# A fused attention and feed-forward block on eight cores: its list of steps laid in a new order

## What was changed

No function but `schedule()` is changed. It holds the same steps, each once; their order is new, and with it the banks that they get. The X of pair 7 stood in three blocks of 2, 4 and 2, the first inside P of pair 5; they now stand in two blocks of 4, the first right behind seven of the eight P of pair 5. The other pairs' X keep their blocks (one of 8 for pair 0, two of 4 for pairs 1 to 6). `move`, `load`, `split`, `K_again`, the low parts and the table loads have moved by several places throughout. The two diffs that follow are the part around pairs 5 to 7, the start of cross attention and the end.

```diff
@@ pairs 5 to 7
-    do(("Y", 4), ("Q", 7), ("K", 7, 1), ("add", 5, 7), ("move", 6), ("Q_low", 7), ("K_again", 7, 1), ("P", 5, 0), ("P", 5, 1), ("load", "qk", 11))
-    do(("X", 7, 0), ("X", 7, 1), ("P", 5, 2), ("P", 5, 3), ("P", 5, 4), ("P", 5, 5), ("P", 5, 6), ("P", 5, 7), ("split", "ca_wv", 1), ("K_low", 7, 1))
-
-    do(("S", 6, 0), ("X", 7, 2), ("X", 7, 3), ("X", 7, 4), ("X", 7, 5), ("recip", 5), ("S", 6, 1), ("load", "w2"), ("S", 6, 2), ("S", 6, 3))
-    do(("D", 5), ("normalise", 5), ("X", 7, 6), ("X", 7, 7), ("S", 6, 4), ("S", 6, 5), ("S", 6, 6), ("S", 6, 7), ("columns", 7), ("add", 6, 5))
+    do(("columns", 6), ("add", 5, 7), ("Y", 4), ("K", 7, 1), ("K_again", 7, 0), ("Q_low", 7), ("move", 6), ("K_low", 7, 1), ("P", 5, 0), ("P", 5, 1))
+    do(("P", 5, 2), ("P", 5, 3), ("P", 5, 4), ("P", 5, 5), ("P", 5, 6), ("split", "ca_wv", 1), ("X", 7, 0), ("X", 7, 1), ("X", 7, 2), ("X", 7, 3))
+
+    do(("S", 6, 0), ("K_again", 7, 1), ("S", 6, 1), ("P", 5, 7), ("D", 5), ("S", 6, 2), ("load", "qk", 11), ("recip", 5), ("load", "w2"))
+    do(("normalise", 5), ("S", 6, 3), ("S", 6, 4), ("X", 7, 4), ("X", 7, 5), ("X", 7, 6), ("X", 7, 7), ("S", 6, 5), ("load", "o", 10), ("S", 6, 6))
@@ start of cross attention
-    do(("cross_V", 0, 1), ("load", "qk", 12), ("turn_own", 0), ("Q", 8), ("h_low", 4), ("cross_K_low", 3), ("Q_low", 8), ("Q", 9), ("cross_V", 1, 0))
-    do(("cross_X", 0, 0), ("cross_X", 0, 1), ("Q", 10), ("load", "qk", 13), ("Q", 11), ("Q_low", 9), ("move", 8), ("table", "Exp"), ("cross_X", 1, 0))
-    do(("bias", 1), ("Q_low", 10), ("load", "qk", 14), ("cross_X", 1, 1), ("move", 9), ("Q_low", 11), ("cross_X", 2, 0), ("load", "qk", 15))
+    do(("load", "qk", 13), ("load", "qk", 14), ("turn_own", 0), ("Q", 8), ("load", "qk", 15), ("Q", 9), ("h_low", 4), ("cross_K_low", 3))
+    do(("Q_low", 8), ("cross_V", 1, 0), ("cross_X", 0, 0), ("cross_X", 0, 1), ("move", 8), ("Q", 10), ("Q_low", 9), ("Q", 11), ("table", "Exp"))
+    do(("cross_X", 1, 0), ("Q_low", 10), ("cross_X", 1, 1), ("move", 9), ("Q_low", 11), ("cross_X", 2, 0), ("cross_X", 2, 1), ("cross_V", 1, 1))
```

```diff
@@ the end
-    do(("gate", 7), ("linear", 6), ("hidden_low", 4), ("hidden_high", 4), ("hidden_high", 5), ("linear", 7), ("hidden_low", 5), ("hidden_low", 6))
-    do(("down", 2), ("down", 3), ("store",), ("down", 4), ("hidden_low", 7), ("down", 5), ("down", 6), ("hidden_high", 6), ("residual", 2))
-    do(("down", 7), ("hidden_high", 7))
+    do(("gate", 7), ("hidden_low", 5), ("down", 2), ("linear", 7), ("hidden_high", 4), ("hidden_high", 5), ("down", 3), ("down", 4), ("hidden_low", 6))
+    do(("hidden_high", 6), ("down", 5), ("down", 6), ("hidden_high", 7), ("hidden_low", 7), ("down", 7), ("residual", 2), ("store",))
```

More of the change, by code:

```diff
@@ L76, in do @@
         out.extend(steps)
[L78 to L118, removed]
@@ L119, in schedule @@
-    do(("X", 6, 5), ("X", 6, 6), ("X", 6, 7), ("K_low", 7, 0), ("K", 7, 0), ("load", "o", 9), ("add", 5, 6), ("columns", 6), ("S", 5, 7))
-    do(("Y", 4), ("Q", 7), ("K", 7, 1), ("add", 5, 7), ("move", 6), ("Q_low", 7), ("K_again", 7, 1), ("P", 5, 0), ("P", 5, 1), ("load", "qk", 11))
-    do(("X", 7, 0), ("X", 7, 1), ("P", 5, 2), ("P", 5, 3), ("P", 5, 4), ("P", 5, 5), ("P", 5, 6), ("P", 5, 7), ("split", "ca_wv", 1), ("K_low", 7, 1))
-    do(("S", 6, 0), ("X", 7, 2), ("X", 7, 3), ("X", 7, 4), ("X", 7, 5), ("recip", 5), ("S", 6, 1), ("load", "w2"), ("S", 6, 2), ("S", 6, 3))
@@ L130, in schedule @@
-    do(("split", "qk", 11), ("load", "o", 11), ("load", "w1"), ("cross_K", 0), ("cross_K_low", 0), ("P", 7, 0), ("P", 7, 1), ("P", 7, 2))
-    do(("P", 7, 3), ("D", 7), ("P", 7, 4), ("P", 7, 5), ("P", 7, 6), ("P", 7, 7), ("Y", 6), ("cross_K", 1), ("Y", 7), ("load", "o", 12), ("residual", 0))
-    do(("fill_cross",), ("cross_K", 2), ("root", 2), ("cross_K_low", 1), ("cross_K_low", 2), ("cross_V", 0, 0), ("centre", 2), ("cross_K", 3))
-    do(("cross_V", 0, 1), ("load", "qk", 12), ("turn_own", 0), ("Q", 8), ("h_low", 4), ("cross_K_low", 3), ("Q_low", 8), ("Q", 9), ("cross_V", 1, 0))
@@ L134, in schedule @@
-    do(("cross_X", 0, 0), ("cross_X", 0, 1), ("Q", 10), ("load", "qk", 13), ("Q", 11), ("Q_low", 9), ("move", 8), ("table", "Exp"), ("cross_X", 1, 0))
-    do(("bias", 1), ("Q_low", 10), ("load", "qk", 14), ("cross_X", 1, 1), ("move", 9), ("Q_low", 11), ("cross_X", 2, 0), ("load", "qk", 15))
-    do(("cross_X", 2, 1), ("move", 10), ("cross_V", 1, 1))
+    do(("ring", FIRST_RING), ("warm", 13, PV_BANK), ("fill", 0), ("stats", 0), ("root", 0), ("K_again", 0, 0), ("centre", 0), ("turn", 0, 0))
+    do(("turn", 0, 1), ("h_low", 0), ("h_low", 1), ("split", "qk", 0), ("split", "wv", 0), ("stats", 1), ("root", 1), ("warm", 6, PV_BANK))
@@ new lines, in schedule @@
+    do(("centre", 1), ("Q", 0), ("K", 0, 0), ("turn", 1, 0), ("K_again", 0, 1), ("turn", 1, 1), ("V", 0, 0), ("h_low", 2), ("V", 0, 1), ("h_low", 3))
+    do(("K", 0, 1), ("K_low", 0, 0), ("V", 0, 2), ("V", 0, 3), ("Q_low", 0), ("split", "qk", 1), ("fill", 1), ("K_low", 0, 1), ("bias", 0))
+    do(("X", 0, 0), ("X", 0, 1), ("X", 0, 4), ("X", 0, 5), ("table", "Exp"), ("X", 0, 2), ("X", 0, 3), ("X", 0, 6), ("X", 0, 7), ("columns", 0))
+    do(("move", 0), ("K_low", 1, 0), ("Q_low", 1), ("K_again", 1, 0), ("K", 1, 0), ("K_again", 1, 1), ("split", "wv", 1), ("Q", 1), ("load", "qk", 4))
@@ new lines, in schedule @@
+    do(("V", 0, 4), ("split", "qk", 2), ("K", 1, 1), ("K_low", 1, 1), ("load", "qk", 5))
+    do(("ring", RING), ("V", 0, 5), ("V", 0, 6), ("V", 0, 7))
+    do(("S", 0, 0), ("S", 0, 1), ("X", 1, 0), ("X", 1, 1), ("X", 1, 2), ("X", 1, 3), ("S", 0, 2), ("S", 0, 3), ("V", 1, 0), ("S", 0, 4), ("X", 1, 4))
+    do(("X", 1, 5), ("X", 1, 6), ("X", 1, 7), ("S", 0, 5), ("S", 0, 6), ("S", 0, 7), ("K", 2, 0), ("columns", 1), ("P", 0, 0), ("P", 0, 1))
+    do(("P", 0, 2), ("P", 0, 3), ("P", 0, 4), ("P", 0, 5), ("P", 0, 6), ("P", 0, 7), ("move", 1), ("K_low", 2, 0), ("D", 0), ("split", "o", 0))
@@ new lines, in schedule @@
+    do(("S", 1, 0), ("K_again", 2, 0), ("load", "qk", 6), ("split", "ctx"), ("Q", 2), ("recip", 0), ("S", 1, 1), ("S", 1, 2), ("K", 2, 1))
+    do(("Q_low", 2), ("K_again", 2, 1), ("split", "qk", 3), ("V", 1, 1), ("S", 1, 3), ("K_again", 3, 0), ("S", 1, 4), ("K_low", 2, 1), ("V", 1, 2))
+    do(("normalise", 0), ("X", 2, 0), ("X", 2, 1), ("X", 2, 2), ("X", 2, 3), ("S", 1, 5), ("S", 1, 6), ("K_low", 3, 0), ("K", 3, 0), ("S", 1, 7))
+    do(("X", 2, 4), ("X", 2, 5), ("X", 2, 6), ("X", 2, 7), ("P", 1, 0), ("P", 1, 1), ("P", 1, 2), ("P", 1, 3), ("P", 1, 4), ("P", 1, 5), ("P", 1, 6))
@@ new lines, in schedule @@
+    do(("P", 1, 7), ("D", 1), ("recip", 1), ("columns", 2), ("o_low", 0), ("split", "o", 1), ("Q_low", 3), ("move", 2), ("Q", 3), ("V", 1, 3))
+    do(("o_high", 0), ("K_again", 3, 1), ("K", 3, 1), ("V", 1, 4), ("K_low", 3, 1), ("Y", 0), ("normalise", 1), ("split", "qk", 4), ("load", "o", 5))
+    do(("S", 2, 0), ("o_high", 1), ("load", "qk", 7), ("S", 2, 1), ("S", 2, 2), ("V", 1, 5), ("S", 2, 3), ("split", "qk", 5), ("X", 3, 0))
+    do(("X", 3, 1), ("X", 3, 2), ("X", 3, 3), ("S", 2, 4), ("load", "o", 6), ("o_low", 1), ("S", 2, 5), ("V", 1, 6), ("X", 3, 4), ("X", 3, 5))
@@ new lines, in schedule @@
+    do(("X", 3, 6), ("X", 3, 7), ("S", 2, 6), ("Q_low", 4), ("Q", 4), ("S", 2, 7), ("K_low", 4, 0), ("K", 4, 0), ("columns", 3), ("K", 4, 1))
+    do(("Y", 1), ("move", 3), ("split", "qk", 6), ("K_again", 4, 0), ("load", "qk", 8), ("P", 2, 0), ("P", 2, 1), ("P", 2, 2), ("P", 2, 3))
+    do(("P", 2, 4), ("P", 2, 5), ("P", 2, 6), ("P", 2, 7), ("D", 2), ("K_low", 4, 1), ("X", 4, 0), ("X", 4, 1), ("X", 4, 2), ("X", 4, 3))
+    do(("S", 3, 0), ("S", 3, 1), ("S", 3, 2), ("V", 1, 7), ("recip", 2), ("S", 3, 3), ("normalise", 2), ("S", 3, 4), ("S", 3, 5), ("load", "o", 7))
@@ new lines, in schedule @@
+    do(("K_again", 4, 1), ("K_again", 5, 0), ("S", 3, 6), ("X", 4, 4), ("X", 4, 5), ("X", 4, 6), ("X", 4, 7), ("Y", 2), ("S", 3, 7), ("K", 5, 0))
+    do(("Q", 5), ("columns", 4), ("K", 5, 1), ("load", "qk", 9), ("Q_low", 5), ("K_low", 5, 0), ("P", 3, 0), ("P", 3, 1), ("P", 3, 2), ("P", 3, 3))
+    do(("P", 3, 4), ("P", 3, 5), ("P", 3, 6), ("P", 3, 7), ("D", 3))
+    do(("S", 4, 0), ("K_low", 5, 1), ("S", 4, 1), ("move", 4), ("split", "qk", 7), ("X", 5, 0), ("X", 5, 1), ("X", 5, 2), ("X", 5, 3), ("load", "ca_wv"))
@@ new lines, in schedule @@
+    do(("K_again", 5, 1), ("load", "ca_wk"), ("recip", 3), ("S", 4, 2), ("S", 4, 3), ("S", 4, 4), ("S", 4, 5), ("normalise", 3), ("S", 4, 6))
+    do(("X", 5, 4), ("X", 5, 5), ("X", 5, 6), ("X", 5, 7), ("K", 6, 0), ("columns", 5), ("load", "o", 8), ("K_low", 6, 0), ("S", 4, 7), ("move", 5))
+    do(("K_low", 6, 1), ("K_again", 6, 0), ("K_again", 6, 1), ("Y", 3), ("Q", 6), ("K", 6, 1), ("P", 4, 0), ("P", 4, 1), ("P", 4, 2), ("P", 4, 3))
+    do(("P", 4, 4), ("P", 4, 5), ("P", 4, 6), ("P", 4, 7), ("D", 4), ("Q_low", 6), ("split", "ca_wv", 0), ("X", 6, 0), ("X", 6, 1), ("X", 6, 2))
@@ new lines, in schedule @@
+    do(("X", 6, 3), ("recip", 4))
```

(60 more changed lines are left out.)

## What the kernel has to compute

```python
h = layernorm(x, ln1)                        # x: (2, 1024, 256), float32
x = attention(h, h, sa_w*) + x               # 16 heads of 64
h = layernorm(x, ln2)
x = attention(h, ctx, ca_w*) + x             # ctx: (2, 154, 192)
h = layernorm(x, ln3)
p = h @ ff_w1 + ff_b1                        # (2, 1024, 2048)
a, gate = p[..., :1024], p[..., 1024:]
return a * gelu(gate) @ ff_w2 + ff_b2 + x

def attention(xq, xkv, wq, wk, wv, wo, bo):
    q, k, v = heads(xq @ wq), heads(xkv @ wk), heads(xkv @ wv)
    p = softmax(einsum("bihd,bjhd->bhij", q, k) * 64 ** -0.5)
    return merge(einsum("bhij,bjhd->bihd", p, v)) @ wo + bo
```

## Baseline

| | |
|---|---|
| time, median of 3 | 232.47 us (232.36 to 235.32) |
| profiled execution | 232.9 us |
| its span, slowest core | 231.1 us (all cores 229.7 to 231.1) |
| PE busy | 221.2 us (96%), 1484 matmuls |
| DVE, ACT, POOL busy | 164.7, 135.7, 125.0 us |
| chain that ended last | PE 87%, DVE 5%, DMA 3%, issue 2% |

### Its profile

The page is one execution under the profiler, slowest core; times in us unless marked ns, Lnnn a source line. Parts: engine busy times, 40 slices in busy tenths (PEclk is TensorE's granted clock), DMA queues, the critical chain, the costliest instruction groups (busy, mean ns, idle before and its releaser), DMA issues.

```text
span 231.1 us, 4341 instructions; the slowest of 8 cores (229.7 to 231.1 us)
## 1 busy us (share of the span) xinstructions
PE 221.2 (96%) x1484; PEld 174.5 (76%) x1484; DVE 164.7 (71%) x300; ACT 135.7 (59%) x278; POOL 125.0 (54%) x102
## 2 busy tenths in 40 slices
PE   7769999999999999999999999999889999999995
PEld 7658787777678777768777577877667778688994
DVE  1888896585686757839988986058784999865353
ACT  2257497547546664735766262959799865645441
POOL 8062846839816844948877371997205638162000
PEclk9979999999999999999999999999999999999999
DMA  4997312023203132049242441008611012000001
GB/s 116 307 176 197 94 46 91 5 45 91 48 0 88 48 73 45 15 123 251 51 114 44 109 169 23 3 0 233 221 26 25 10 18 46 3 0 0 3 0 45
DMA packets 14404, 17.34 MB, mean 75 GB/s; under 512 B 6032, under 2 KB 9840, under 8 KB 13936
## 3 DMA queue, kind: packets, MB, share of 16 engines
q1 hardware_dynamic: 14240, 17.07, 28.5%
q10 hardware_dynamic: 144, 0.01, 0.1%
HBM read 12.58 MB, written 0.26 MB: 56 GB/s over the span
## 4 chain that ended last, share of the span: by engine, by line
PE 87%; DVE 5%; DMA 3%; issue 2%; ACT 1%; POOL 1%; SPq 0%; DVEq 0%; ACTq 0%; POOLq 0%
PE psum L534 63%; PE psum L658 11%; PE psum L625 4%; PE psum L777 3%; DMA probs<-in_x 2%; PE psum L746 2%; PE psum L812 2%; PE psum L552 1%; DVE h_full L905 1%; DVE keys L940 1%; DMA queries_late<-max_cols 1%; PE psum L561 1%; DVE queries L949 1%; DVE prob_sums L976 1%; DVE max_parts L956 1%
## 5 line engine op out<-in xcount | busy, mean ns | idle before, releaser
L1146 ACT ACTIVATE probs<-psum 128x512 f32<-128x512 f32 (+1 forms) x80 | 42.6, 602 | 29.9 <-PE psum L534 29.7
L1282 POOL TENSOR_TENSOR prob_sums<-prob_sums,probs 128x512 f32<-128x512 f32 x39 | 50.1, 1286 | 7.2 <-ACT probs L1146 2.4
L956 DVE TENSOR_REDUCE max_parts<-psum 128x1 f32<-128x512 f32 x64 | 39.8, 683 | 11.7 <-PE psum L625 11.6
L534 PEld LDWEIGHTS psum<-queries,keys 128*128 128x128 f32 x256 | 32.4, 190 | 5.5 <-issue 4.5
L981 DVE RECIPROCAL recip<-psum 128x256 f32<-128x256 f32 x16 | 28.1, 1755 | 11.6 <-PE psum L534 11.5
L534 PE MATMUL psum<-queries,keys 128*128 128x256 f32 x256 | 35.6, 288 | 0.0
L1282 POOL TENSOR_TENSOR prob_sums<-probs 128x512 f32<-128x512 f32 (+1 forms) x12 | 15.4, 1285 | 30.6 <-ACT probs L1146 30.6
L534 PE MATMUL psum<-h_both,pair_wqk_hi 128*128 128x512 f32 (+1 forms) x96 | 28.5, 384 | 2.5 <-POOL pair_wqk_lo L1253 2.5
L658 PE MATMUL psum<-probs,values 128*64 128x256 f32 x256 | 29.8, 383 | 0.0
L940 DVE TENSOR_TENSOR keys<-psum,keys 64x512 fp32r<-64x512 f32 x32 | 22.0, 689 | 9.6 <-ACT keys L1101 9.2
L1101 ACT ACTIVATE keys<-psum 64x512 fp32r<-64x512 f32 x32 | 19.0, 593 | 12.1 <-PE psum L534 11.8
(11 more groups left out here) (121 smaller groups left out, 408.6 us busy)
## 6 DMA issues: line engine op xcount, KB each, us to landing
keys<-keys SPq DMA_DIRECT2D x32, 128.0 KB, 2.4
pair_wqk<-in_qk_self SPq DMA_DIRECT2D x8, 256.0 KB, 5.1
w<-in_ff_w SPq DMA_DIRECT2D x1, 2048.0 KB, 10.2
probs<-in_x SPq DMA_DIRECT2D x4, 256.0 KB, 5.7
wv<-in_sa_wv SPq DMA_DIRECT2D x2, 512.0 KB, 8.5
pair_wo<-in_sa_wo SPq DMA_DIRECT2D x8, 128.0 KB, 7.5
pair_wqk<-in_q_cross SPq DMA_DIRECT2D x8, 128.0 KB, 2.3
pair_wo<-in_ca_wo SPq DMA_DIRECT2D x8, 128.0 KB, 2.7
```

Source lines behind the costliest of these rows:

```text
L534: mm = pe.matmul(out_ap, w, x, start=first and i == 0, stop=last and i == len(pairs) - 1, skip_group_check=True)
L956: dve.tensor_reduce(m_part[:, J % 2, h, t, half:half + 1], psum[:, bank_of(item), :], AX.X, ALU.max).then_inc(s_x_read, 1)
L1146: act.activation(prob(U)[0:n, :], psum[0:n, bank, :], ACT.Exp, scale=SCALE).then_inc(s_exp, 1)
L1282: pool.tensor_tensor(total, first, prob(U)[0:n], ALU.add).then_inc(s_acc, 1)
```

## Expected

The prediction took TensorE to bound the kernel wherever the order is new. Its terms, -0.2 - 0.25 + 0.1, gave about -0.35 us, from 232.47 to about 232.1, rounded to 232.0 us, 8 times in 10 between 230.8 and 233.2.

## Measured

Run time went up by 1.0%.

The changed kernel is slower: a median of 235.29 us against 232.95 us over 20 executions each, which hold disturbed executions too; these are left out here and in all that follows, which leaves medians of 234.99 and 232.54 us and a ratio of 1.0102, 95% interval 1.0073 to 1.0131, some 2.4 us. The profiled execution took 234.38 us against 232.9.

What follows compares the result with a forecast made beforehand.

Steps and rivals of the forecast that it cites:

- TensorE bounds the kernel wherever the order is new: Whole reordered part: TensorE busy 221.2 of 231.1 us, without a gap in mid self attention, other engines 11 to 15 of 20.
- The same products, so the same time: TensorE's products: the list keeps them all, so time can go only where products change company or where TensorE waits.
- Adjacency: Pair 7 beside P: standing there brings nothing, P taking 3.60 us either way and X the usual 0.67.
- Gain from waits: X's wait for the keys' low part (0.3 us) and the cross pairs' maxima (0.2): 0.5 at most, half counted.
- 0.2 for the block: Products for the maxima of pair 7: going from three blocks to two saves 0.2 us.
- Cost of the new order: A load ahead of the first cross-maxima move, and one "down" fewer covering the last hidden block: 0.1 us back.
- fewer products behind the last hidden block: Feed-forward end: one "down" fewer covers the last hidden block; part of an estimated 0.1 us loss.
- The named way to the slower side: VectorE around pairs 5 and 6 delays X and K some 0.5 us, first cross-maxima move late by 0.5: 233.8 us.

## Looking back

### Why the prediction was wrong

The forecast was a small gain, from 232.47 to 232.0 us, with 230.8 to 233.2 as its range; the kernel became 1.0% slower (0.7 to 1.3%), some 2.4 us. (The terms of the forecast gave 232.1, and 232.0 was called their rounding.)

**The main cause** is two stalls of VectorE in cross attention (between the denominators of the first cross pair and the last output projection). The new order puts two subtractions of VectorE that read both operands from SBUF (the low part of the head outputs, o_low(9) and o_low(13)) where GpSimd is at work: they took 1.40 and 1.78 us in place of 0.43. VectorE had no slack there, so what stood behind it came late: the maxima of the last pairs and their DMA into the queries, and the last head outputs. TensorE, which had run through that stretch in 29.0 us on every core, waited 0.4 us for maxima, 0.9 for their DMA, 0.3 and 0.6 for outputs, and needed 31.7. With only the first subtraction put behind the reciprocal that follows it, the kernel took 1.0059 of the time before; with only GpSimd's work moved off the second, 1.0064; with both, 1.0010, in place of 1.0102, and with TensorE's order of products left as changed. The two stalls so carry 2.1 of the 2.7 us that this stretch lost. With the whole stage put back into its old order the stretch took 29.0 us again and the kernel 0.9994 of the time before.

**"TensorE bounds the kernel wherever the order is new"**: this was the step that failed, and with it the sum, which had no term for an operation of another engine growing longer. It was read from TensorE's share of the whole span (221.2 of 231.1 us) and from one window of self attention, 20 of 20 us with the other engines at 11 to 15. In cross attention VectorE was busy 6.51 of 7 us even before, and there an operation that took 1 us longer became a wait of TensorE. How full VectorE is does not decide it alone: with the new order a like subtraction in self attention took 1.04 us and a conversion 1.35 in place of 0.42, and TensorE waited behind neither. What counts is how soon TensorE needs what comes behind. "The same products, so the same time" held only where every other engine kept up.

**Adjacency.** The claim was that products for the maxima gain nothing from standing beside value products and that a block fewer saves 0.2 us. Four such products take 0.67 us and P 3.60 us after the change too, and the block that now stands right behind P took 0.80, so adjacency bought nothing. The saving of one block was not measured alone.

**Gain from waits, sized at 0.25 us, and 0.2 for the block.** The mechanism held and the size was off: the 0.3 us wait for the keys' low part is gone, and from the first product for the maxima to the first cross projection the mean core took 136.4 us in place of 137.4. Of that 1.0 us, 0.45 at most were foreseen. The traces put 0.7 of it into pair 7's products for the maxima: their three blocks took 0.43, 1.30 and 0.43 us up to the next product's start, and the two now take 0.80 and 0.67. The long one held the wait, so a wait listed at 0.3 us cost 0.6 against a block that ran through.

**Cost of the new order, sized at 0.1 us.** The forecast looked for it on the DMA queue, at a load that stands ahead of the first move of cross maxima and waits for the fourth query projection of cross attention. That mechanism was right and too small: in all five profiles with this order of loads the move was issued 1.5 us or more later, and on 27 of 40 cores the first cross scores started late, by 0.6 us on the mean of all cores. Putting two loads behind the moves, with both stalls removed, took the kernel from 1.0010 to 0.9985 of the time before, about 0.4 us by the mean span of the cores; the two intervals overlap. The other half of this term, fewer products behind the last hidden block, cost nothing: the feed-forward products took 17.07 us in both. The term that was missing is the stall, 2.1 us.

**The named way to the slower side** (VectorE late around pairs 5 and 6, the first move of cross maxima late by 0.5 us, 233.8 us) was right in its second part and not in its first. The move did come late, but self attention became faster, and the stalls that carry the loss stand in neither place.

What stays open: 0.6 us of the lost stretch that stay with the rest of the new order (a wait for the DMA of the maxima ahead of the last scores). The stretches of the two profiled executions add to +1.4 us, and their times differ by 1.5 (234.38 against 232.9), below the 2.4 us of the comparison. That is the choice of executions: the profiled one of the changed kernel was 0.6 us quicker than its median of 234.99, that of the kernel before 0.4 us slower than its 232.54.

### What to carry to other kernels

When only the order of steps changes, read the stage where the second engine has the least slack, not the stage with the fullest first one: a table of the engines' busy time by stretch over the whole span shows it. Then look at what each VectorE operation that reads only SBUF stands beside on GpSimd: here the fix was one swap on VectorE and one step moved on ScalarE, with no change of the products. Such a stall is no idle time in a profile but a longer instruction, so a table of waits doesn't show it. An order tuned to within tenths of a microsecond also depends on who starts first: a subtraction that began 0.26 us ahead of GpSimd took 0.36 us, and one that began 0.32 us behind it took 1.78. Last, an engine that issues transfers in the order of the list passes a wait on: one load that waited for a projection held back the small transfer behind it by 1.5 us.

### What the runs showed of the hardware

The subtraction with two SBUF operands waits for the end of a GpSimd operation that already runs, and isn't merely slowed: it took 1.30 us with GpSimd's 1.27 us addition begun 0.25 us ahead of it, 1.40 with one begun 0.16 us ahead, and 1.92 with GpSimd's subtraction on the feed-forward weights begun 0.18 us ahead; when it began 0.26 us ahead of GpSimd it took 0.36. Whether the two stood beside each other for 1.0, 1.1 or 1.5 us, it ended 0.28 us behind GpSimd's operation (185.03 and 185.31 us, 184.84 and 185.12, 203.19 and 203.47). Alone it takes 0.36 to 0.43, so little or none of its work was done meanwhile. Reciprocals that read PSUM kept their 1.74 to 1.76 us while GpSimd was working. The Trainium skill, page "SBUF — State Buffer", section "Who interferes with whom", has this rule: a DVE instruction with two SBUF inputs contends with a GpSimd instruction that reads SBUF, the shared ports are an exclusive lock, and the order of issue decides which of the two is blocked. This case's traces agree where VectorE comes second (it waits) and where it comes first (it takes its 0.36 us); that GpSimd then waits for VectorE, no run here shows.

It is not only subtractions. In the changed kernel a conversion on VectorE, which reads one SBUF tile and writes another, stood still in the same way, 1.35 us in place of 0.42, and ended 0.28 us behind GpSimd's addition:

```profile
51.45 1.35 DVE L915 CAST pair_wqk_hi<-pair_wqk 128x512 fp32r<-128x512 f32 x1
51.23 1.29 POOL L1279 TENSOR_TENSOR prob_sums<-probs 128x512 f32<-128x512 f32 x1 [3.45 <-ACT probs L1143]
```

A short wait of TensorE can cost more than itself. With both stalls removed (one swap on VectorE, one table load moved on ScalarE) one core waited 0.9 us for the DMA of the maxima. TensorE had been busy 1.54 of the 2.40 us before 170.4 us, and its granted clock then fell. Windows of that core (length, PE, PEld, DVE, ACT, POOL, PEclk, DMA share, GB/s):

```profile
168.00:170.40 2.40, 1.54 (x6) 0.72 (x6) 2.10 (x5) 2.36 (x4) 0.00 (x0) 1.00 0.10 1
170.40:173.00 2.60, 2.57 (x13) 2.60 (x14) 0.48 (x1) 0.86 (x3) 0.00 (x0) 0.52 0.06 1
```

A grant of 0.52 is near the lower of its two levels, 1.2 GHz. That core took 16.3 us from Q(8) to D(8) where the others took 13.7 to 14.8. Two other cores of the same execution waited as long (0.9 us) at the same place and kept their clock at 1.00, so the wait alone doesn't decide it; what does stays open.
